# Linear attention in plain fp32 with the parities on the two row halves, and the second half's layer norm behind the first half's routing

**Profile.** The page is one execution under the profiler, slowest core; times in us unless marked ns, Lnnn a source line. Parts: engine busy times, 40 slices in busy tenths (PEclk is TensorE's granted clock), DMA queues, the critical chain, the costliest instruction groups (busy, mean ns, idle before and its releaser), DMA issues. The chain is left out here.

```text
span 1076.9 us, 12320 instructions
## 1 busy us (share of the span) xinstructions
PE 581.8 (54%) x3397; PEld 470.7 (44%) x3397; DVE 698.7 (65%) x1125; ACT 406.4 (38%) x688; POOL 591.7 (55%) x559
## 2 busy tenths in 40 slices
PE   3887937040301885876299531997237875781000
PEld 3786935040301874776244231443136865781000
DVE  6377781959620895789876599764468884894111
ACT  1363234041201873775233231332317765780000
POOL 0143330503777777777577301777007777775775
PEclk9998967555655998999589865898558997995555
DMA  4003960001113896885711000111116976872211
GB/s 114 6 1 52 347 194 1 0 1 59 61 46 102 256 284 212 241 262 158 116 25 24 14 1 5 52 46 53 51 39 198 284 245 201 266 220 53 55 35 38
DMA packets 126199, 118.91 MB, mean 110 GB/s; under 512 B 24917, under 2 KB 111525, under 8 KB 126147
## 3 DMA queue, kind: packets, MB, share of 16 engines
q1 hardware_dynamic: 56104, 54.93, 16.8%
q10 hardware_dynamic: 53659, 38.16, 12.3%
q0 software_dynamic: 16384, 25.20, 8.6%
HBM read 42.73 MB, written 44.04 MB: 81 GB/s over the span
## 5 line engine op out<-in xcount | busy, mean ns | idle before, releaser
L1029 POOL DMA_INDIRECT blocks_x<-L_ffnmhl,L_ffnslot x192 | 198.2, 1032 | 160.6 <-DVE L_ffnslot L1282 103.0
L1041 POOL DMA_INDIRECT gy_last<-blocks_y,L_ffnslot x128 | 130.1, 1016 | 52.7 <-issue 38.4
L1041 POOL DMA_INDIRECT L_ffngy<-blocks_y,L_ffnslot x128 | 130.7, 1021 | 39.0 <-issue 39.0
L1082 PE MATMUL L_ffnps<-ident,L_ffnxb 128*128 128x128 f32 x384 | 65.6, 300 | 129.3 <-DMA L_ffnxb<-blocks_x 120.0
L1298 DVE TENSOR_TENSOR L_ffnwr<-L_ffnwb,L_ffnwr 128x640 fp32r<-128x640 f32 x96 | 78.8, 823 | 71.9 <-ACT L_ffnwr L1151 71.4
L1098 PE MATMUL L_ffnps<-L_ffnxt,L_ffnwr 128*128 128x256 f32 x768 | 118.8, 299 | 2.2 <-ACT L_ffngate L1167 1.7
L1151 ACT CAST L_ffnwr<-L_ffnwb 128x640 fp32r<-128x640 f32 x96 | 69.8, 727 | 110.2 <-issue 86.2
L1029 POOL DMA_INDIRECT blocks_x<-L_ffnlhl,L_ffnslot x64 | 66.2, 1034 | 81.6 <-DVE L_ffnslot L1282 62.4
L1082 PEld LDWEIGHTS L_ffnps<-ident,L_ffnxb 128*128 128x128 f32 x384 | 44.9, 151 | 140.0 <-issue 109.4
L1098 PEld LDWEIGHTS L_ffnps<-L_ffnxt,L_ffnwr 128*128 128x128 f32 x768 | 101.7, 197 | 3.9 <-issue 2.4
L1109 PE MATMUL L_ffnps<-L_ffnwr,L_ffnhlo 128*128 128x128 f32 x384 | 91.4, 277 | 0.0
(11 more groups left out here) (293 smaller groups left out, 1360.4 us busy)
## 6 DMA issues: line engine op xcount, KB each, us to landing
L_ffnwb<-WR SPq DMA_DIRECT2D x192, 160.0 KB
L_ffnxb<-blocks_x ACTq DMA_DIRECT2D x96, 256.0 KB
blocks_x<-zeros SPq DMA_DIRECT2D x2, 6144.0 KB, 29.8
blocks_y<-L_ffnyb ACTq DMA_DIRECT2D x96, 128.0 KB
WR<-in_L_ffn_w SPq DMA_DIRECT2D x10, 512.0 KB, 10.3
blocks_x<-L_ffnmhl,L_ffnslot POOLq DMA_INDIRECT x192, 2.2
Xc<-in_x SPq DMA_DIRECT2D x4, 512.0 KB, 7.2
L_ffngy<-blocks_y,L_ffnslot POOLq DMA_INDIRECT x128
```

Of the source, the lines that this page charges most:

```text
L1029: pool.indirect_dma_start(self.XD[part], bass.IndirectOffsetOnAxis(self.slot[:, part, k, t:t + 1], 0), self.HL[part][:, t].rearrange("p a ...
L1041: pool.indirect_dma_start(self.GY[part][:, k, t], None, self.YD[part], bass.IndirectOffsetOnAxis(self.slot[:, part, k, t:t + 1], 0)).then_ ...
L1082: ins = pe.transpose(ps[:, j % 2, s * P:(s + 1) * P], self.xb[:, j % 4, s], K["ident"][:])
```

**Old kernel.**

| what | value |
| --- | --- |
| median of three runs | 1078.81 us |
| profiled execution, its own time | 1078.77 us |
| span of the profile | 1076.9 us |
| PE busy over the span | 581.8 us (54%) |
| DVE / ACT busy | 698.7 us (65%) / 406.4 us (38%) |
| POOL busy | 591.7 us (55%) |
| linear stage, first to last instruction of DVE | 518.61 to 752.3 us |
| first chunk's values of the first half (PE, L1521), alone | 539.18 to 551.6 us |
| 540 to 560 us: PE busy of 20 us, granted clock | 19.46 us, 0.89 |
| 560 to 580 us: PE busy of 20 us, granted clock | 20.00 us, 1.00 |
| 640 to 660 us (routing): PE busy of 20 us, granted clock | 4.10 us, 0.59 |
| 700 to 720 us: PE busy of 20 us, granted clock | 19.86 us, 1.00 |

**Computes.**

```python
def _L3_attn_ref(x, qkv_w, qkv_b, lunchbox, proj_w, proj_b):
    scale = max(D, Rr) ** (-0.5)
    h = x @ qkv_w + qkv_b
    h = jnp.transpose(h, (0, 2, 1)).reshape(Bsz, 2, Hh, D, Nseq)
    q, v = (h[:, 0], h[:, 1])
    attn = jnp.einsum('bhdn,dr->bhrd', q, lunchbox) * scale
    res = jnp.einsum('bhrd,bhdn->bhnd', attn, v)
    out = res.reshape(Bsz, Nseq, Hh * D) @ proj_w + proj_b
    return out
...
t = t + _L3_attn_ref(_ln_t(t), ...)
t = t + _L3_ffn_ref(_ln_t(t), ...)      # top 2 of 16 experts for each token
```

**Patch.** The values are computed from the raw weights: one matmul for a parity and a pair of heads, with 64 rows (the parity's half of the partitions) and 128 columns, each parity into its own bank. They stay in plain fp32: ScalarE's rounding (`vh`) and VectorE's rest (`vl`) go, and the projection is 8 plain fp32 matmuls for a chunk with block-diagonal weights into one bank, in place of 16 fp32r ones into two. Turning back takes a 64-wide `twin` matrix in place of the identity of 128, and the residual is two additions for a chunk in place of four. The loads of weights and biases follow the new layout. In the routing of the first half, the second half's layer norm and its transposes go behind the routing on TensorE, ScalarE and VectorE; the sum of the gathered expert rows (`combine`) stays inside.

```diff
 def load_linear(...):
+        for s in range(2):
+            for a in range(2):
+                sp.dma_start(LW["wraw"][rows, s, :, a, :], weights[s, a]).then_inc(loaded, 16)
...
             @block.tensor
-                def value(n):
+                def value(k, h):
...
-                    pe.matmul(ps[:, n % 2, :], wv[:, h].rearrange("p a c -> p (a c)"),
-                              xT[:, BC * (k % KP):BC * (k % KP + 1)].rearrange("p b n -> p (b n)"), start=True, stop=True
-                              ).then_inc(v_mm, 1)
+                    for par in range(2):
+                        rows = slice(par * C, (par + 1) * C)
+                        pe.matmul(ps[:, n % 2 * 2 + par, :], wraw[rows, 1, h].rearrange("p a c -> p (a c)"),
+                                  xT[rows, BC * (k % KP):BC * (k % KP + 1)].rearrange("p b n -> p (b n)"),
+                                  start=True, stop=True).then_inc(v_mm, 1)
...
-                    for part, v in enumerate((vh, vl)):
-                        v = v[:, k % 2].rearrange("p h n -> p (h n)")
-                        ins = pe.matmul(ps[:, 3 + 2 * (k % 2) + half, :], pw[:, jj].rearrange("p a c -> p (a c)"),
-                                        v[:, half * 2048 + jj:(half + 1) * 2048:4],
-                                        start=(jj == 0 and part == 0), stop=(jj == 3 and part == 1))
+                    ins = pe.matmul(ps[:, 4 + k % 2, :], pwb[:, step].rearrange("p a c -> p (a c)"),
+                                    vg[:, k % 2, par].rearrange("p h n -> p (h n)")[:, jj:HP * BC * P:4],
+                                    start=(step == 0), stop=(step == H3 - 1))
...
-                    ins = pe.transpose(ps[:, (7, 2)[b // 2], step % 4 * P:(step % 4 + 1) * P],
-                                       oT[:, k % 2, b, par].rearrange("p h m -> p (h m)"), K["ident"][:])
+                    ins = pe.matmul(ps[:, 6 + k % 2, step * C:(step + 1) * C],
+                                    oT[:, k % 2, b, par].rearrange("p a h m -> p (a h m)"), twin[:], start=True, stop=True)
...
-                            if k + 1 < (part + 1) * KP:
-                                value((k + 1) * H3 + step)
+                            if k + 1 < (part + 1) * KP and step % 2 == 0:
+                                value(k + 1, step // 2)
...
-                        mix_next.route_tensor(pe, 0, next_tokens)
+                        mix_next.route_tensor(pe, 0)
+                        next_tokens()
             @block.scalar
-                def high(k, h):
...
-                    act.copy(vh[:, k % 2, h], vg[:, n % 4]).then_inc(vh_done, 1)
...
-                        mix_next.route_scalar(act, 0, lambda: tokens(1))
+                        mix_next.route_scalar(act, 0)
+                        tokens(1)
             @block.vector
-                def low(n):
...
-                    dve.tensor_tensor(vl[:, n // H3 % 2, n % H3], vg[:, n % 4], vh[:, n // H3 % 2, n % H3].bitcast(F32),
-                                      ALU.subtract).then_inc(vl_done, 1)
...
-                def last_tokens():
-
+                def last_rows():
                     mix.combine(dve, then, PARTS - 1)
-                    ln.part_vector(dve, then, 1)
...
-                        mix_next.route_vector(dve, then, 0, last_tokens)
+                        mix_next.route_vector(dve, then, 0, last_rows)
+                        ln.part_vector(dve, then, 1)
```

More of the change, by code:

```diff
@@ L789, in _ @@
                                  ).then_inc(loaded, 16)
-                load_linear(sp, A, LW, later, (zeroed, 3))
+                load_linear(sp, A, LW, later)
             @block.gpsimd
@@ L795, in _ @@
                 pool.memset(wbd[:], 0.0).then_inc(zeroed, 1)
-                pool.memset(LW["pbias"][:], 0.0).then_inc(zeroed, 1)
                 ln.pool(pool)
@@ L1408, in _, with load_linear @@
                         mix.combine(dve, then, part)
-def load_linear(sp, A, LW, loaded, zeroed):
+def load_linear(sp, A, LW, loaded):
+    weights = A["L3_attn_qkv_w"].rearrange("c (s a h d) -> s a c h d", s=2, a=2, d=C)
+    bias = A["L3_attn_qkv_b"].rearrange("(s a h d) -> s a d h", s=2, a=2, d=C)
     for k in range(2):
         rows = slice(k * C, (k + 1) * C)
[L1416 to L1419, removed]
+        for s in range(2):
+            for a in range(2):
+                sp.dma_start(LW["wraw"][rows, s, :, a, :], weights[s, a]).then_inc(loaded, 16)
+        sp.dma_start(LW["bq"][rows], bias[0, k], allow_slow_non_contiguous=True).then_inc(loaded, 16)
+        sp.dma_start(LW["bv"][rows], bias[1, k], allow_slow_non_contiguous=True).then_inc(loaded, 16)
         sp.dma_start(LW["lb"][rows], A["L3_attn_lunchbox"]).then_inc(loaded, 16)
[L1421 to L1424, removed]
+        sp.dma_start(LW["praw"][rows], A["L3_attn_proj_w"].rearrange("(j d) o -> d j o", d=C)).then_inc(loaded, 16)
+        sp.dma_start(LW["pbias"][rows], A["L3_attn_proj_b"].rearrange("(o a) -> o a", a=1)).then_inc(loaded, 16)
+    sp.wait_ge(loaded, 16 * 18)
 def stage_linear(nc, sem, A, K, X, WR, weights_in, LW, mix, mix_next):
@@ L1437, in stage_linear @@
     BP = B // PARTS
+    HP = H3 // 2
     with ExitStack() as st:
@@ L1444, in stage_linear @@
         sx = sb("sx", [P, B])
-        wv = sb("wv", [P, H3, 2, C])
-        wq = sb("wq", [P, H3, 2, C])
-        pw = sb("pw", [P, 4, 2, C], F32R)
+        pwb = sb("pwb", [P, H3, 2, C])
+        twin = sb("twin", [P, C])
         wraw, praw, pbias, bq, bv, lb = (LW[n] for n in ("wraw", "praw", "pbias", "bq", "bv", "lb"))
         ls = sb("ls", [P, 1])
[L1450 to L1454, removed]
+        gain = sb("gain", [P, HP, B])
+        vg = sb("vg", [P, 2, 2, HP, BC * P])
+        rxs = sb("rxs", [P, 5, BC * P], F32R)
+        oT = sb("oT", [P, 2, BC, 2, 2, HP, 16])
         own_v, normed, w_ready = (sem("l_" + n) for n in ("ov", "nm", "wr"))
         xt_mm, xt_ev, g_mm, sx_ready = (sem("l_" + n) for n in ("xm", "xe", "gm", "sx"))
-        v_mm, v_ev, vh_done, vl_done, o_mm, o_ev, t_mm, t_ev = (
-            sem("l_" + n) for n in ("vm", "ve", "vh", "vl", "om", "oe", "tm", "te"))
+        v_mm, v_ev, o_mm, o_ev, t_mm, t_ev = (sem("l_" + n) for n in ("vm", "ve", "om", "oe", "tm", "te"))
         def out(g):
@@ L1474, in lend @@
             return t[:, a * TH * E:(a + 1) * TH * E].rearrange("p (x y) -> p x y", x=b)
-        vgf, oTf = vg[:].rearrange("p k n -> p (k n)"), oT[:].rearrange("p g b a h m -> p (g b a h m)")
-        mix_next.routing_room(st, "l", range(1), ps[:], sq=ln.sq, xs=vh[:, 0, 0:4],
+        vgf = vg[:].rearrange("p k a h n -> p (k a h n)")
+        mix_next.routing_room(st, "l", range(1), ps[:], sq=ln.sq, xs=rxs[:, 0:4],
                               **{name: lend(vgf, k, TH) for k, name in enumerate(("lg", "key", "one1"))},
-                              **{name: lend(oTf, k, E) for k, name in enumerate(("cum", "off"))},
-                              tot=vh[:, 0, 4].rearrange("p (e t) -> p e t", e=E),
+                              **{name: lend(vgf, k + 3, E) for k, name in enumerate(("cum", "off"))},
+                              tot=rxs[:, 4].rearrange("p (e t) -> p e t", e=E),
                               xm=xn[:].rearrange("p b a c -> p (b a c)").rearrange("p (q a c) -> p q a c", a=2, c=2 * C))
@@ L1508, in sums @@
                     pe.wait_ge(sx_ready, part + 1)
-                    for h in range(H3):
-                        ins = pe.matmul(ps[:, 2, h * BP:(h + 1) * BP], wq[:, h].rearrange("p a c -> p (a c)"),
+                    for h in range(HP):
+                        ins = pe.matmul(ps[:, 7, h * BP:(h + 1) * BP], wraw[:, 0, h].rearrange("p a c -> p (a c)"),
                                         sx[:, part * BP:(part + 1) * BP], start=True, stop=True)
                     ins.then_inc(g_mm, 1)
-                def value(n):
-                    k, h = n // H3, n % H3
+                def value(k, h):
+                    n = k * HP + h
@@ L1517, in value @@
                     if n >= 2:
-                        pe.wait_ge(v_ev, n - 1)
-                    if k % KP == 0 and h < 2:
+                        pe.wait_ge(v_ev, 2 * (n - 1))
+                    if k % KP == 0 and h == 0:
                         pe.wait_ge(xt_ev, k + KP)
-                    pe.matmul(ps[:, n % 2, :], wv[:, h].rearrange("p a c -> p (a c)"),
-                              xT[:, BC * (k % KP):BC * (k % KP + 1)].rearrange("p b n -> p (b n)"), start=True, stop=True
-                              ).then_inc(v_mm, 1)
+                    for par in range(2):
[3 more added lines that the diff above has]
+                                  start=True, stop=True).then_inc(v_mm, 1)
@@ L1525, in project @@
                 def project(k, step):
-                    half, jj = step // 4, step % 4
-                    if jj == 0:
+                    par, jj = step % 2, step // 2
+                    if step == 0:
                         if k >= 2:
```

(99 more changed lines are left out.)

**Effect.** New time over old: 1.0184, so slower.

The change made the kernel slower: 1098.29 us (median of 10 runs) against 1078.87 us for the kernel before in runs of the same kind, a ratio of 1.0184 with a 95% interval from 1.0156 to 1.0211. The profiled execution took 1097.52 us, its span is 1095.7 us.

What follows compares the result with a forecast made beforehand. GpSimd's scatter was taken to bound the linear stage, TensorE its first half. Layer norm 10.7 plus 5 us gave 15.7 us without overlap, about 21.5 partial, 26 full; expected between the first two: 1058 us, range 1050 to 1066.

Steps and rivals of the forecast that it cites:

- The step that failed: First half, TensorE: a 1.78 us step is two value and two projection passes, 0.445 us each; number of passes unchanged.
- The prediction's rival: Plain fp32 projection reading every fourth element takes four passes' time: 7.1 us more per chunk, near 1120 us; slower: chance 0.03.
- Row halves overlap: First half's passes on different row halves: partial overlap hides 12 x 0.445 us = 5.3 us more; full gives about 15 us.
- no overlap: Linear stage, row-half passes one after another: 10.7 + 5 = 15.7 us gained in sum.
- a partial one: Linear stage, at least one of four passes in a pair hidden: about 21.5 us gained in sum.
- The scatter's end sets the next stage: End of linear stage: GpSimd's chain sets the next stage, which begins at 763.30 us, 10.1 us behind the scatter.
- Moving the layer norm gains 10.7 us: Layer norm ahead of `slot`, 638.05 to 648.71 us: moving it starts the scatter 10.7 us earlier, booked in full.
- the slack of the second half: Second half of the attention: exposed transposes and a ScalarE table load, perhaps 5 us, fall mostly inside its slack.
- The savings on VectorE and ScalarE are mostly hidden: First half, TensorE the limit: first chunk's values about 2 us less, narrower turns and shorter drains about 3, 5 in all.

**Why the prediction was wrong.**

The main cause: each of the 64 projections is now a plain fp32 matmul that streams its 512 elements 16 bytes apart, and a pass of it (it has two) takes 0.945 us, where the prediction reckoned 0.445 us. With the projection reading neighbouring elements instead, and nothing else changed in the changed kernel, a pass took 0.48 us, the linear stage 218.4 us in place of 266.5, and the kernel 1049.5 us against 1080.5 us for the kernel before, measured beside it; the changed kernel had taken 1098.3 against 1078.9 us. With the tokens sorted beforehand, so that the same projection reads runs of 32 elements and the whole reference is computed, it took 1047.5 us. The read distance of one operand is the whole difference between 2.8% faster and 1.8% slower. How much of the 2.8% the new design brings is open: in the kernel before, neighbouring reads alone (in the fp32r projection) gave 1.6%, and no run joins those to the moved layer norm.

- **The step that failed.** The prediction split a step of 1.78 us, two value passes and two projection passes, into four equal passes of 0.445 us and concluded that the same number of passes costs the same. The four were alike by coincidence. The value passes were plain fp32 and read neighbouring elements; the projection passes were fp32r and read every fourth. With the distance taken away in the kernel before, the step fell to 1.33 us, so an fp32r pass is 0.22 us without it (1.33 us less two value passes of 0.445 us, halved) and was doubled by it. At this distance a plain fp32 pass is twice an fp32r pass, just as without it: two projection steps cost 3.78 us where 1.78 us was reckoned. The change put a plain fp32 read on the one operand that was already paying for its distance.
- **A rule that bore on it.** The Trainium skill says it on the page "SBUF — State Buffer", in the section "Door 1: The DMA port swizzle": SBUF has lines of 16 bytes, a read stream needs at least two hits in a line for full bandwidth, and so the reach of a stride depends on the type. The runs agree with the two hits: a plain fp32 pass took 0.48 us for neighbours, 0.50 us at 8 bytes, 0.945 us at 16 bytes. The page also gives 4 fp32 elements as the reach that is free; read as a step of 4 elements, which is these 16 bytes, the measurement contradicts it. The page gives no size for the loss; here it is a factor of 2 for both types.
- **The way to slower was named, and dismissed.** The prediction's rival was just this, a projection with four passes' time, at 7.1 us more for a chunk (4 images) and 1120 us in all; to any slowdown it gave a chance of 0.03. Mechanism and size of a projection were right (3.78 us for two, 3.56 by the rival). It was too dear in all because it left out what the change gives back: a chunk with values and turns grew from 15.1 to 20.8 us (four pairs of steps of 5.20 us), by 5.7 us. A half, at four chunks, grew by 14.6 and 13.9 us where the rival has 28. In the first half, besides the 1.4 us a chunk, the first chunk's values became 3.3 us shorter, and two waits of TensorE for VectorE's additions to `X`, 2.1 and 1.8 us, are gone.
- **Row halves overlap, better than reckoned.** The forecast of 1058 us lay between no overlap and a partial one with one of the four value passes of a pair of steps hidden, 0.445 us. Four value passes for a pair took 1.06 us, where two full-height matmuls after each other take 1.78 us (four passes of 0.445 us in the kernel before). The Trainium skill, "TensorE: Matmul & The Clock Gate", section "Part 3: Packing small matmuls — row/col tiling", states that matmuls on different row groups run concurrently; the trace agrees, with a speedup of 1.7 for two halves. It took 0.72 us off each pair of steps, against 2.0 us that two projection steps added.
- **The scatter's end sets the next stage: right, as long as it ends last.** The scatter is GpSimd's 64 indirect DMAs for the mixture behind the attention. In the kernel before with fp32r passes reading neighbours, VectorE was idle for 22.8 us, until 10.1 us behind the scatter's end. In the changed kernel the other chain grew past it: the first half ended 14.6 us later than before (613.4 to 627.9 us), the second half took 13.9 us more behind its channel sums (VectorE's sums over the tokens, with which it starts), and the moved layer norm added 3.4 us, together 31.8 us on VectorE's last residual. Before, the next stage had begun 11.0 us behind that residual, and now 0.9 us, so 10.1 us of slack took up the start of it, and 21.8 us came through.
- **Moving the layer norm gains 10.7 us: wrong in size and, in company, in sign.** The prediction booked the full 10.7 us because the exposed work would fit into the slack of the second half. But that slack was 10.1 us, as large as the gain, and starting the scatter earlier uses it up. Done alone in the kernel before, the move gave 5.0 us in the trace and 6 to 7 us in the times (ratio 0.9931): the exposed work, 14.0 us between the routing and the channel sums where 10.7 us were inside, made the second half end last. Beside the slow projection, where the second half ends last anyway, it cost 3.5 us: the stage took 266.5 us with it and 263.0 us without. By the kernels' times the cost was some 8 us, with an uncertainty as large. What did come true is the scatter's own start: in the changed kernel it begins 43.8 us behind the end of the first half, and 54.5 us before.
- **The savings on VectorE and ScalarE are mostly hidden: right.** Of 45 and 39 us less work the first half shows two things. The first chunk's values took 8.6 us (538.45 to 547.00) where they had taken 11.9 us; the prediction had 2 us for this. And the 3.9 us of waits for VectorE's additions are gone. They are gone with neighbouring elements too, where TensorE takes 3.36 us for a pair of steps against 3.79 us before, so it is not the slow projection that hides them; whether the fewer additions or the turns' new banks end them was not tried.

**What to carry to other kernels.**

Before a matmul's type is changed, read the access pattern of what it streams beside the time of its passes: passes of equal length may be a fast type at a dear distance and a slow type at none. Where the operand that a matmul streams steps by 16 bytes, look for an earlier copy that can sort the data; here that cost 0.4 us for each of eight copies and made the same design 2.8% faster than the kernel before. When work is moved off the path to one of two chains that end a stage, book no more than the gap to the other chain, and count what the move exposes there.

**What the runs showed of the hardware.**

- A pass of 512 columns at the granted clock of 1.00: plain fp32 0.48 us with neighbouring elements, 0.50 us at 8 bytes and 0.945 us at 16 bytes; fp32r 0.22 us with neighbouring elements and 0.445 us at 16 bytes (from steps of 1.33 and 1.78 us, each with two value passes of 0.445 us).
- Two plain fp32 matmuls of 64 rows on the two row halves, each with two passes and its own bank, take 1.06 us together.
- After the last indirect DMA of GpSimd at the end of a stage, the next stage began 10.1 us later, in the kernel before (753.2 to 763.30 us), with neighbouring elements in the projection (722.2 to 732.31 us), with every second element (723.6 to 733.71 us), with the tokens sorted (726.3 to 736.33 us) and with neighbouring fp32r elements (741.9 to 751.97 us). Where VectorE ended last, 29 us behind the scatter's end in the changed kernel and 10.6 us with the layer norm moved alone, 0.9 us passed between VectorE's end and the next stage. What GpSimd does in the 10.1 us was not tried.
- ScalarE's copy of 128x512 elements took 0.97 us with a write that steps by 128 bytes (the tokens sorted), against 0.59 us in order (the kernel before).
